# One order of stages for every turn of the first half, with the layer norms of a turn together in its second step

## What was changed

The norms of the single tiles get two sets of buffers, slot 2 for the first norm and slot 3 for the second, and the waits that kept the shared set apart are gone. In every turn of the first half, the first one included, `back` now passes: addition and statistics in step 0, second norm and transposes (behind the next gate projection) in step 1, high and low parts and logits in step 2, route exponentials, choice and ranks in step 3, weighing in step 5 (step 4 in the last turn), and the copy of the route in step 0 of the next turn. `front` has its first norm and transposes in step 1, its exponentials and first sums in step 3, the end of the sums in step 4, and mixing in step 5. The first turn's `back` is the fifth tile (`early`) in all stages.

```diff
+    def norm_slot(self, norm):
+        return 3 if self.slot == 2 and norm is self.second_norm else self.slot
...
+        def norm_sets(name, shape):
+            return [sb(f"{name}{i}", shape(n)) for i, n in enumerate((NT, NT, 1, 1))]
...
             def power(u, norm):
                 pool.wait_ge(var_ready, norm + 1)
-                if u.slot == 2 and u is not early:
-                    if norm is u.first_norm:
-                        pool.wait_ge(h_normed, u.n)
-                    else:
-                        pool.wait_ge(k_normed, u.n + 1)
...
# GpSimd
             for u in first_units:
                 power(u, u.second_norm)
-            power(early, early.second_norm)
...
+                    if back and k == 0:
+                        power(back, back.second_norm)
                     if front and k == 0:
                         power(front, front.first_norm)
-                    if front and k == 5:
-                        power(front, front.second_norm)
                     ahead = k // GT + 1
                     if ahead == 1 or not final:
                         split_low(ahead % 2, k % GT, it * 2 + (half * GROUPS + ahead))
-                    if back and k == 0:
+                    if back and k == 2:
                         keep_low(back)
...
-            with pool.Fori(0, TURNS - 1) as it:
-                turn(0, it, later(it + 3), later(it + 2))
+            turn(0, 0, later(3), early)
+            with pool.Fori(0, TURNS - 2) as again:
+                turn(0, again + 1, later(again + 4), later(again + 3))
...
# ScalarE
-                beside = {1: lambda: take_h(back), 2: all_exps}
-                if first_turn:
-                    beside[0] = lambda: (take_route(first_routed), norm_h(early))
+                beside = {0: first_step, 1: norms, 2: lambda: take_h(back), 3: all_exps}
+                if not front:
+                    beside[5] = lambda: take_route(routed)
...
-                    if front and k == (1 if first_turn else 0):
-                        norm_x(front)
-                    if front and k == TURN_STEPS - 1:
-                        norm_h(front)
-                    if back and k == TURN_STEPS - 1:
-                        take_route(routed)
...
# TensorE
-                    if back and first_turn and k == 1:
-                        project(n + 1, half, 0, 0, 2, 0)
-                        turn_h(back)
...
-                    if front and k == 1:
-                        turn_kv(front)
-                    if back and k == 3:
-                        ranks(routed)
-                    if front and k == 5:
-                        turn_mixed(front)
                     if half == 0 and first_turn and k == 0:
                         keep_clock(5)
-                    elif half == 0 and first_turn and k == 1:
-                        pass
                     elif k < TURN_STEPS - 1 or not last_turn:
                         project(n + 1, half, 0, (k + 1) // GT % 2, (k + 1) % GT, ...)
...
+                    if back and k == 1:
+                        turn_h(back)
+                    if front and k == 1:
+                        turn_kv(front)
+                    if back and k == 2:
+                        logits(routed)
+                    if front and k == 5:
+                        turn_mixed(front)
                     if k > 0:
                         down(n - 1, ...)
...
-                    if back and k == 0 and not first_turn:
-                        turn_h(back)
-                    if back and k == 1:
-                        logits(routed)
-                    if back and k == 5:
+                    if back and k == 3:
+                        ranks(routed)
+                    if back and k == (5 if front else 4):
                         turn_parts(routed)
...
# VectorE
-                beside = {0: [(stats_x, front)], 1: [(h_low, back), (largest, routed)],
-                          2: [(choose, routed), (begin_sums, front)], 3: [(end_sums, front)],
-                          4: [(mix, front), (weigh, routed)], 5: [(add_mixed, front)]}
-                if first_turn:
-                    beside[0] = [(add_mixed, early)] + beside[0]
+                beside = {0: [(add_mixed, back), (stats_x, front)], 2: [(h_low, back), (largest, routed)],
+                          3: [(choose, routed), (begin_sums, front)], 4: [(end_sums, front)],
+                          5: [(mix, front), (weigh, routed)]}
+                if not front:
+                    beside[4] = [(weigh, routed)]
+                    del beside[5]
```

More of the change, by code:

```diff
@@ L127, in sets @@
             return [sb(f"{name}{i}", shape(n), dt) for i, n in enumerate((NT, NT, 1))]
+        def norm_sets(name, shape):
+            return [sb(f"{name}{i}", shape(n)) for i, n in enumerate((NT, NT, 1, 1))]
         PAIRS = BPT * KT
[L130 to L134, removed]
+        stats, mv = norm_sets("stats", lambda n: [P, n, 6]), norm_sets("mv", lambda n: [P, n, 2])
+        var, rstd = norm_sets("var", lambda n: [P, n]), norm_sets("rstd", lambda n: [P, n])
+        neg_mean, offset = norm_sets("neg_mean", lambda n: [P, n]), norm_sets("offset", lambda n: [P, n])
+        normed = norm_sets("normed", lambda n: [P, n, C])
         keys = sets("keys", lambda n: [P, n * PAIRS, S])
@@ L348, in power @@
                 pool.wait_ge(var_ready, norm + 1)
-                if u.slot == 2 and u is not early:
-                    if norm is u.first_norm:
-                        pool.wait_ge(h_normed, u.n)
-                    else:
-                        pool.wait_ge(k_normed, u.n + 1)
-                chain.link(pool.tensor_tensor(rstd[u.slot][:], var[u.slot][:], neg_half[:, 0:u.tiles], ALU.pow))
-                pool.tensor_tensor(offset[u.slot][:], neg_mean[u.slot][:], rstd[u.slot][:], ALU.mult).then_inc(rstd_ready, 1)
+                row = u.norm_slot(norm)
+                chain.link(pool.tensor_tensor(rstd[row][:], var[row][:], neg_half[:, 0:u.tiles], ALU.pow))
+                pool.tensor_tensor(offset[row][:], neg_mean[row][:], rstd[row][:], ALU.mult).then_inc(rstd_ready, 1)
             def keep_low(u):
@@ L386, in turn @@
                         split_low(ahead % 2, k % GT, it * 2 + (half * GROUPS + ahead))
-                    if back and k == 0:
+                    if back and k == 2:
                         keep_low(back)
-            with pool.Fori(0, TURNS - 1) as it:
-                chain.enter(it, 2)
-                turn(0, it, later(it + 3), later(it + 2))
-            chain.leave(TURNS - 1)
+            turn(0, 0, later(3), early)
+            with pool.Fori(0, TURNS - 2) as again:
+                chain.enter(again, 2)
+                turn(0, again + 1, later(again + 4), later(again + 3))
+            chain.leave(TURNS - 2)
             turn(0, TURNS - 1, None, later(TURNS + 1))
@@ L435, in exps, with norm_apply @@
                 last.then_inc(keys_ready, 1)
-            def norm_apply(u, to, src, ready, norm):
+            def norm_apply(u, src, ready, norm):
                 act.wait_ge(rstd_ready, norm + 1)
+                row = u.norm_slot(norm)
                 for t in range(u.tiles):
                     tile = u.tile + t
-                    last = nc.scalar.activation(to[u.slot][:, t, :], src[:, bass.ds(tile, 1), :] if u.slot == 2 else src[:, tile, :],
-                                                ACT.Identity, bias=offset[u.slot][:, t:t + 1], scale=rstd[u.slot][:, t:t + 1])
+                    last = nc.scalar.activation(normed[row][:, t, :], src[:, bass.ds(tile, 1), :] if u.slot == 2 else src[:, tile, :],
+                                                ACT.Identity, bias=offset[row][:, t:t + 1], scale=rstd[row][:, t:t + 1])
                 last.then_inc(ready, 1)
@@ L447, in norm_x @@
                 act.wait_ge(x_landed[u.slot], 32 if u.slot == 0 else 16)
-                norm_apply(u, normed, x_sb, k_normed, u.first_norm)
+                norm_apply(u, x_sb, k_normed, u.first_norm)
             def norm_h(u):
-                norm_apply(u, normed_h, x1, h_normed, u.second_norm)
+                norm_apply(u, x1, h_normed, u.second_norm)
             def invert():
@@ L533, in step, with turn, first_step, norms @@
                 nc.scalar.activation(t_hi[k % 2][:], t_sb[:], ACT.Copy).then_inc(t_hi_ready, 1)
-            def turn(half, it, front, back, routed, first_turn=False, final=False):
+            def turn(half, it, front, back, routed, before=None, first_turn=False, final=False):
+                def first_step():
+                    if first_turn:
+                        take_route(first_routed)
+                    elif before:
+                        take_route(before)
+                def norms():
+                    norm_h(back)
+                    if front:
+                        norm_x(front)
                 def all_exps():
@@ L538, in all_exps @@
                         exps(front)
-                    if back:
```

(39 more changed lines are left out.)

## The program it belongs to

```python
# x, ctx: (16, 64, 256); w, u: (256,)
k, v = layernorm(x), ctx
for t in range(64):                       # _wkv, written with running maxima
    y[:, t] = (p + exp(u + k[:, t]) * v[:, t]) / (q + exp(u + k[:, t]))
    p = exp(w) * p + exp(k[:, t]) * v[:, t]
    q = exp(w) * q + exp(k[:, t])
x = x + y
h = layernorm(x).reshape(1024, 256)
probs = softmax(h @ gate_w)               # gate_w: (256, 32)
w8, sel = top_k(probs, 8); w8 = w8 / sum(w8)
# each expert takes its first C = 2 * (8192 // 32) = 512 pairs; the others are dropped
for e in range(32):                       # w_gate, w_up: (256, 96), w_down: (96, 256)
    out[t_e] += w_e * ((silu(h[t_e] @ w_gate[e]) * (h[t_e] @ w_up[e])) @ w_down[e])
x = x + out
```

## The kernel as it stood

| | |
|---|---|
| time, median of 3 runs | 273.46 us (271.75 to 275.55) |
| the profiled execution: its time, its span | 274.06 us, 272.3 us |
| busy PE / PEld / DVE / ACT / POOL | 246.9 / 190.6 / 134.8 / 133.4 / 161.3 us |
| PE matmuls in the span | 1077 |
| chain that ended last, by engine | PE 62%, issue 13%, DVE 11%, POOL 5%, ACT 4% |
| DMA | 22.24 MB, mean 82 GB/s |

### Profiler output for the unedited kernel

How to read it: one execution, slowest core, us unless ns; L and a number is a source line. 1 busy time by engine, 2 the same in 40 slices (tenths; PEclk the granted TensorE clock), 3 DMA queues, 4 the chain that set the end, 5 groups by cost and what they waited for, 6 DMA issues and landing times.

```text
span 272.3 us, 4017 instructions
## 1 busy us (share of the span) xinstructions
PE 246.9 (91%) x1077; PEld 190.6 (70%) x1077; DVE 134.8 (49%) x334; ACT 133.4 (49%) x239; POOL 161.3 (59%) x140
## 2 busy tenths in 40 slices
PE   6529997299997999899999999999999999999993
PEld 1414484187876887687878787878778787878772
DVE  5598956217853685458725344234424333334233
ACT  2981430853536935595458454525344353534420
POOL 5161200724776679657876784868685867768620
PEclk9999999858999999999999999999999999999998
DMA  6945100000505042512341324141415050700002
GB/s 201 266 144 143 41 2 0 1 1 12 169 15 159 16 118 74 137 36 62 111 118 58 99 76 131 46 120 54 133 40 140 33 156 17 225 28 0 0 2 78
DMA packets 43359, 22.24 MB, mean 82 GB/s; under 512 B 34128, under 2 KB 43344, under 8 KB 43344
## 3 DMA queue, kind: packets, MB, share of 16 engines
q1 hardware_dynamic: 42496, 21.63, 27.6%
q10 hardware_dynamic: 848, 0.43, 0.5%
HBM read 21.01 MB, written 1.05 MB: 81 GB/s over the span
## 4 chain that ended last, share of the span: by engine, by line
PE 62%; issue 13%; DVE 11%; POOL 5%; ACT 4%; DMA 2%; ACTq 1%; POOLq 0%; DVEq 0%
PE bank L686 37%; PE bank L704 7%; PE bank L708 7%; PE bank L705 6%; POOL wlo L342 3%; PE bank L603 2%; DMA bonus_sb<-in_L_xattn_u_dram 2%; PE bank L643 1%; DVE bank L900 1%; DVE t_sb L1037 1%; DVE state L888 1%; PE bank L693 1%; DVE t_sb L1031 1%; DVE state L890 1%; POOL rstd L355 1%
## 5 line engine op out<-in xcount | busy, mean ns | idle before, releaser
L374 POOL TENSOR_TENSOR t_lo<-t_sb,t_hi 128x512 fp32r<-128x512 f32 x47 | 60.8, 1294 | 59.5 <-ACT t_hi L533 57.6
L342 POOL TENSOR_TENSOR wlo<-raw,whi 128x768 fp32r<-128x768 f32 x48 | 88.5, 1845 | 7.9 <-ACT whi L502 7.7
L686 PE MATMUL bank<-h_hi,whi 128*128 128x512 f32 x192 | 80.9, 421 | 0.0
L1031 DVE TENSOR_TENSOR t_sb<-bank,s_sb 128x512 f32<-128x512 f32 x48 | 33.2, 692 | 91.7 <-ACT s_sb L528 59.5
L686 PE MATMUL bank<-h_lo,whi 128*128 128x512 f32 x192 | 76.5, 399 | 0.0
L686 PE MATMUL bank<-h_hi,wlo 128*128 128x512 f32 x192 | 76.5, 398 | 0.0
L533 ACT ACTIVATE t_hi<-t_sb 128x512 fp32r<-128x512 f32 x48 | 30.3, 632 | 86.2 <-DVE t_sb L1037 86.2
L502 ACT ACTIVATE whi<-raw 128x768 fp32r<-128x768 f32 x48 | 39.9, 836 | 9.3 <-PE bank L708 8.1
L686 PEld LDWEIGHTS bank<-h_hi,wlo 128*128 128x128 f32 x192 | 36.5, 190 | 8.8
L686 PEld LDWEIGHTS bank<-h_hi,whi 128*128 128x128 f32 x192 | 36.9, 192 | 7.7
L686 PEld LDWEIGHTS bank<-h_lo,whi 128*128 128x128 f32 x192 | 36.7, 191 | 7.7
(11 more groups left out here) (121 smaller groups left out, 196.3 us busy)
## 6 DMA issues: line engine op xcount, KB each, us to landing
raw<-in_L_ffn_w_gate_dram SPq DMA_DIRECT2D x16, 384.0 KB
raw<-in_L_ffn_w_up_dram SPq DMA_DIRECT2D x16, 384.0 KB
raw<-in_L_ffn_w_down_dram SPq DMA_DIRECT2D x48, 128.0 KB
out_dram<-x SPq DMA_DIRECT2D x4, 256.0 KB, 2.6
x_sb<-in_x_dram SPq DMA_DIRECT2D x1, 512.0 KB, 6.7
ctx_tile<-in_ctx_dram SPq DMA_DIRECT2D x4, 128.0 KB, 5.4
x_sb<-in_x_dram SPq DMA_DIRECT2D x1, 256.0 KB, 3.6
ctx_sb<-in_ctx_dram SPq DMA_DIRECT2D x1, 256.0 KB, 4.8
```

Of the source, the lines that this page charges most:

```text
L342: pool.tensor_tensor(split_view(wlo, slot, part), raw_parts(slot, part), split_view(whi, slot, part).bitcast(F32), ALU.subtract).then_inc( ...
L374: pool.tensor_tensor(t_lo[k % 2][:], t_sb[:], t_hi[k % 2][:].bitcast(F32), ALU.subtract).then_inc(t_lo_ready, 1)
L686: last = nc.tensor.matmul(ps[:], up_weight(w, slot, part, k, j), h[:, k, tokens], start=(i == 0), stop=(i == len(terms) - 1))
L1031: nc.vector.tensor_tensor(t1_sb[:], w_ps[:], s_sb[:], ALU.mult).then_inc(t1_ready, 1)
```

## Timing with the edit

The kernel now needs 1.5% less time.

The changed kernel takes 269.42 us (median of 4 runs, 268.43 to 271.63) beside 273.53 us (4 runs); the ratio is 0.9848, interval 0.9803 to 0.9893. That is 4.1 us faster, less than half of what was forecast, and outside the range that was given. The profiled execution has a span of 267.2 us, 5.1 us less than before.

The account below looks back on a forecast made before the run. The prediction took TensorE to bound the kernel through its turns. It summed 3.6 us (first wait), 4.25 (clock) and 2.0 (later turns) to about 9.9 us, from 273.5 to 263.6 us, between 260.5 and 268.5.

Parts of the forecast that it names:

- The wait in the first turn: First turn, TensorE ahead of the key transposes: wait shrinks from 4.6 to about 1 us in two pieces, saving 3.6 us.
- The clock: First turn, behind that wait: no half-clock stretch expected, so 8.5 us at granted clock 0.50 would give back 4.25 us.
- The later turns: Two later turns: 2.8 us of TensorE's waits for keys go, less 0.8 us of new waits, saving 2.0 us.
- The 0.8 us: Allowance for new TensorE waits over the turns, from GpSimd's paired operations and VectorE's mixing and weighing one step later.
- The rival in the prediction: First-turn clock still falls, later mixing and weighing cost 1.5 us in several turns: about 274.5 us; within 2% given 0.11.

## Looking back

### Why the prediction was wrong

Three terms first. A turn is six steps, and each step is the gate and up projections, one product and a down projection. The weights of the route are spread once in every three steps, and the starts of that matmul cut the profiled executions into halves of a turn. "The turns" is all from the first of these starts to the end of the kernel: 228.6 us before, 222.7 us changed.

The main cause of the measured gain is that a 4.6 us wait of TensorE in the first turn, and the half-clock stretch behind it, are gone. The first three steps took 22.29 us before and 14.53 us after, 7.76 us less, where the whole kernel gained 4.1 us in the median and 5.1 us in the profiled executions. The prediction named this cause and sized it almost to the point; it failed on what the other turns would bring.

- The wait in the first turn. It was to shrink from 4.6 to about 1 us, because both norms now come ahead of t_hi, the high part of a product, on ScalarE. It shrank to 0.66 and 0.33 us. Right.
- The clock. 4.25 us were to come back from the 8.5 us at a granted clock of 0.50 (1.2 of 2.4 GHz). In the kernel before, with products of zeros put into the wait so that it stayed as long but was not idle, the clock stayed at 1.00 and the first three steps got 3.99 us shorter. Wait and clock together were forecast at 7.85 us and measured 7.76. Matmuls of 512 columns started 0.43 us apart in the slow stretch and 0.23 us apart in the fast one. The Trainium skill, "TensorE: Matmul & The Clock Gate", section "Part 1: The HAM clock gate", gives 426.7 ns from start to start of such matmuls at 1.2 GHz, which agrees, and 215.7 ns at 2.4 GHz, where this kernel's spacing is about 0.02 us longer.
- The later turns: the step that failed. "2.8 - 0.8 = 2.0": two later waits for the keys (1.5 and 1.2 us) were to go, and new waits to cost 0.8 us over all turns. The old waits fell to 0.4 us each, but from the end of the first three steps to the end of the fourth turn the kernel got 1.8 us longer, 99.5 to 101.3 us. The term was off by 3.8 us. The 0.8 us was an allowance for mixing and weighing, one step later on VectorE, that was not set against how much earlier than TensorE they had been ready.

Where that went is shown by three kernels, each the changed kernel with some transposes of TensorE placed later. With the keys' transposes one down projection later, the turns took 1.9 us less: GpSimd has two pairs of small operations to do in a row and ScalarE two norms, and TensorE, coming from the transposes of h, had 0.33 to 0.38 us to wait for the second norm. With the transposes of the mixed values moved too, nothing more was gained: the wait moved on to the route's parts. With the transposes of the route's parts moved into the next turn as well (and ScalarE's copy of the route with them), another 2.8 us went, and the second halves of the first three turns took 13.2 us, what they had taken before the change (13.3). So the other cost is VectorE's: mixing and weighing, one step later than before, end just as TensorE wants them. In that last kernel all from the end of the first three steps to the end of the fourth turn takes 97.2 us, 2.3 us less than before the change: about the 2.0 us that had been forecast. What the places of these transposes leave is 0.6 us in the fourth turn, which none of the three kernels took away; its cause stays open.

The rows show how that comes about. VectorE in the kernel before, turn 2: the reciprocal, then the two products of the step, then the mixing, which ends at 101.86.

```profile
98.14 1.76 DVE L911 RECIPROCAL inv<-bank 128x256 f32<-128x256 f32 x1
100.11 0.69 DVE L1031 TENSOR_TENSOR t_sb<-bank,s_sb 128x512 f32<-128x512 f32 x1 [0.22 <-ACT s_sb L528]
100.84 0.69 DVE L1037 TENSOR_TENSOR t_sb<-bank,t_sb 128x512 f32<-128x512 f32 x1
101.45 0.41 DVE L933 TENSOR_TENSOR mixed<-bank,inv 128x252 f32<-128x252 f32 x1
```

The weighing ends at 103.32. TensorE took the mixed values at 103.98, 2.1 us after they were there, and the parts at 106.99, 3.7 us after:

```profile
103.13 0.19 DVE L1004 TENSOR_TENSOR parts<-bank,parts 128x32 bf16<-128x32 f32 x1
```

```profile
103.98 0.38 PE L612 MATMUL bank<-ident,mixed 128*128 128x128 f32 x2
...
106.99 0.22 PE L667 MATMUL bank<-ident_bf,parts 128*96 128x128 bf16 x1
107.02 0.48 PE L686 MATMUL bank<-h_hi,whi 128*128 128x512 f32 x1
```

A step is 4.4 us long here (a third of 13.3 us), more than either margin, even with the 1.4 us by which TensorE's mixed transposes moved back too, behind a gate projection. In the changed kernel the order on VectorE is the same, but it lies one step later against TensorE:

```profile
95.30 1.76 DVE L910 RECIPROCAL inv<-bank 128x256 f32<-128x256 f32 x1
97.09 0.69 DVE L1030 TENSOR_TENSOR t_sb<-bank,s_sb 128x512 f32<-128x512 f32 x1
97.82 0.69 DVE L1036 TENSOR_TENSOR t_sb<-bank,t_sb 128x512 f32<-128x512 f32 x1
98.42 0.41 DVE L932 TENSOR_TENSOR mixed<-bank,inv 128x252 f32<-128x252 f32 x1
...
100.10 0.19 DVE L1003 TENSOR_TENSOR parts<-bank,parts 128x32 bf16<-128x32 f32 x1
```

and TensorE, done with its projection, waits for the mixing until 98.89 and takes the parts 0.3 us after they are there:

```profile
98.05 0.40 PE L691 MATMUL bank<-h_hi,wlo 128*128 128x512 f32 x1
98.89 0.44 PE L617 MATMUL bank<-ident,mixed 128*128 128x128 f32 x2 [0.44 <-DVE mixed L932]
...
100.56 0.22 PE L672 MATMUL bank<-ident_bf,parts 128*96 128x128 bf16 x1
101.09 0.47 PE L691 MATMUL bank<-h_hi,whi 128*128 128x512 f32 x1 [0.32 <-issue]
```

The idle time that the rows name (0.44 and 0.32 us) is less than what is lost. From one start to the next, 98.05 to 98.89 is 0.84 us where 0.23 would do, and 100.56 to 101.09 is 0.53 us where the kernel before had 0.03 (106.99 to 107.02): 1.1 us in all for 0.76 us of named waits, of the 1.2 us by which this half of the turn grew (13.28 to 14.48). The rest is inside what the rows count as busy.

- The part ahead of the turns was not in the sum at all; its code hardly changes. In the profiled executions it took 0.76 us longer, and 3.3 us longer in a second one of the changed kernel (47.02 against 43.71). It varies with no change to it: with only the zeros added in the first turn it took 45.95 us. There the first projections had a stretch of matmuls 0.43 us apart, which costs about 1.5 us, and ScalarE got its first weights 1.6 us later. Eight of the ten profiled executions show such a stretch, all but the first ones of the kernel before and of the changed kernel. In two, those with the keys' transposes alone and with all three transposes moved, the half clock came earlier, at 34 us, and held to the middle of these projections, over the route's logits too: the first weights started at 49.32 and 49.77 us. Filling TensorE's idle time ahead of it took it away in neither kernel.

What stays open: the medians moved less than the turns. The turns are 5.9 us shorter and the median 4.1 us. With the zeros in the wait it was 4.0 and 3.0 us, with all three transposes later 10.6 and 8.5 us. So each of these kernels misses 1 to 2 us of what its turns gained. In the profiled executions the turns repeat within 0.1 us, and the part ahead of them was longer than in the kernel before by 0.8, 2.2 and 6.1 us. But two things are not shown: whether the kernel before has its slow stretch ahead of the turns less often, and whether in some of its executions the half clock behind the 4.6 us wait is shorter or absent, so that there is less to gain. Its fastest execution took 271.75 us, 2.3 us less than its profiled one, so something in it varies.

The rival in the prediction (no gain: the clock falls in the first turn nevertheless, and waits of 1.5 us in several turns) had its second half in part: 0.8 to 1.2 us more in the second halves of turns 1 to 3. Its first half did not come: behind the two short waits the granted clock was 1.00. With the first turn's norms moved alone in the kernel before, though, a wait of 1.88 us in the second turn was followed by a half-clock stretch.

### What to carry to other kernels

When a stage moves one step later on one engine, ask of its consumer on the critical engine how much slack it had, in rows: here it had 2.1 and 3.7 us, the move of a 4.4 us step took more, and each of three turns paid about 1 us. A consumer's place in the critical engine's order is free to choose: moving three groups of short transposes behind work that was there anyway made the turns 4.7 us shorter. And an idle wait of several microseconds on TensorE should be priced twice, once for itself and once for the clock behind it (here 4.6 and 4.0 us), but a profile of one execution tells only where the clock fell in that one. Check a clock row against the spacing of equal matmuls before a difference in it is taken for one of the kernels.

### What the runs showed of the hardware

- The clock's fall is not a fixed function of the wait. Behind the idle wait of 4.6 us in the first turn a window of 8.5 us had a granted clock of 0.50 in both profiled executions that had this wait. A wait of 1.88 us was followed by 0.51 for 3.5 us, and the wait in the same place, 1.55 us in three other executions, by none.
- Products of zeros kept the clock in the first turn: 18 of them in 4.05 us, and 1.00 afterwards. Another 23 of them in the idle time ahead of the turns did not keep the first projections from the half clock (0.58 from 36 to 40 us).
- A half-clock stretch can also come in the middle of back-to-back matmuls. In the second execution of the changed kernel the first projections ran at starts 0.23 us apart (0.32 for the first), then eight about 0.42 us apart, then 0.23 again, with no wait among them. What came before were waits of 0.2 and 1.6 us between short matmuls, and another stretch at half-clock spacing (products of zeros 0.43 us apart from 33.7 us).
- The clock row of a profile can read 9 where matmuls run at half-clock spacing. In the kernel before it does so up to 28 us: seven products of zeros took 3.17 us from 19.6 us on, a start every 0.43 us, as in the changed kernel, whose row reads 6 and 5 in that part.
